# A causal attention with a quantised feed-forward: activations kept by token behind the sum over keys, norms by sums along the row, transposing DMAs, and key constants as one-column matmuls

## The chip, the cores and the metric

The kernel runs on all 8 cores of one Trainium2 chip. Each core computes two of the 16 sequences, nothing passes between cores. The metric is the device time in microseconds of the slowest core.

## The reference, cut to what matters

```python
# X: 16 sequences, T = 2048 tokens, E = 1024
q, k, v = X @ Wq.T + bq, X @ Wk.T + bk, X @ Wv.T + bv
scores = q @ k.T / 32;  scores[i, j > i] = -inf
attn = softmax(scores, axis=-2)                 # over the queries i, for each key j
x = layernorm(X + attn @ v)                     # over E, no gain and bias
h = x
for blk in range(3):                            # w = dequant(q, scale), plus a rank-32 product
    y = h @ w[2*blk].T + bias[2*blk]
    y = gelu(layernorm(y) * gamma + beta)
    h = y @ w[2*blk+1].T + bias[2*blk+1] + h
out = layernorm(x + h)
```

## The kernel before, in words

POOLT is one large SBUF tensor in which every buffer is a range of columns; ps are the 8 PSUM banks, SM a tensor of small columns, CF and CB constants. Every instruction is put into one of five queues (PE, DVE, ACT, POOL, SP) by the Python program in the order in which it is written; a queue runs in that order, and a wait holds all that is behind it. So the order of calls is the schedule. Two counters place work that is not written in line: `group_end(u)` (line 203) counts groups, a group being the matmuls that fill one PSUM bank, and units, a unit being one matmul of 512 columns; `after_groups` (195) runs a function some groups later, and `slots_bg` holds the dequantisation, placed by units.

Banks are taken and given back in turn (`bank_take`, `bank_give`). A bank is given back when DVE or ACT has read it, so PE can run at most 8 groups ahead of the engine that empties them.

1. The product Wq.T Wk is made (128 matmuls, lines 341 to 365), then with it for each sequence H (`h_chunk`), V (`v_chunk`), and a constant for each key (`c_bias`, 569: W's row against the tokens, 32 matmuls in four groups of 32 output rows; `c_columns`, 590: 16 one-row f32 matmuls that turn the row into columns). The softmax is over queries, so a row of the score matrix with the key on the partitions (`s_row`, 618) is normalised along its free dimension, and 1/Z is multiplied into V (`z_row`).
2. `pv_chunk` (678) sums over the keys, by feature: 128 features on the partitions, 512 tokens along the row. The mean of V over features is taken out beforehand (`centre_wv`, `centre_bv`), that of X is added by `load_mr` and four two-row matmuls. The variance is a sum over partitions: squares on ACT, one matmul with a matrix of ones for each (`var_mm`, 683, `var_sum`, 700), then Ln, Exp, a product on POOL (729), and a store to x1s by POOL's queue.
3. The feed-forward part keeps the layout. It works on 4 tiles t of 512 tokens for each sequence g; a stage is y1, y2 or y3 over all 4 tiles, and a tile of a stage is 8 groups of 8 matmuls. `y1` (960): 8 groups, ACT adds the bias (1005), DVE squares (1010), a matmul with ones adds the square to the variance (`stat_mm`, 966, three groups later), then Ln and Exp (980, 982), a product on DVE and Gelu on ACT. `y2` (1026): 8 groups, DVE adds into FH (h in f32), ACT makes the bf16 copy that the next y1 multiplies, and in the second block POOL adds x to h (1052), 512 columns at a time. `y3` (1068) has the tokens on the output partitions; h is added to it in PSUM by 8 matmuls of 128 columns with the unit matrix for each group (1091, 1092), `bn_stats` gives the statistics, ACT writes the output.
4. The order of a sequence is y1, y2, y1, y2, y1, y3. Six weight matrices are dequantised in 48 chunks (`dq_load`, `dq_scale`, `dq_lora`, `dq_finish`) beside the attention, one for each 38.2 units: SP loads a chunk, POOL scales it, PE makes the rank-32 product in two matmuls, DVE adds it, for the even matrices ACT subtracts the mean, POOL's queue stores it. Two buffers hold the chunks.

## Time and profile before

| | |
|---|---|
| time, median of 3 runs | 1379.65 us (1354.38 to 1473.52) |
| profiled execution, span of its slowest core | 1347.5 us |
| the lowest run beside that span | 1354.38 us, 6.9 us around the span |
| spans of the 8 cores | 1335.3 to 1347.5 us |
| mean granted TensorE clock of that core | 0.988 |
| PE busy | 1300.4 us, 97% |
| DVE, ACT, POOL busy | 699.3, 709.7, 383.4 us |
| DMA moved | 196.80 MB, 146 GB/s |

The profile is of one execution that is not one of the three runs; its own device time is not given beside it, so the span is set beside the lowest run. PE is TensorE's matmuls, DVE VectorE, ACT ScalarE, POOL GpSimd; SPq is the queue of DMA issues of SyncE. A matmul row of the timeline gives the start of its first matmul and the time to the modelled end of its last; since the ends overlap the next start, what a group costs is the distance between two starts.

### The profile page before, as it was taken

Reading aid. Unit: us, or ns where it says so; the run is one execution under the profiler, and the core shown is the slowest. Engines: PE = TensorE matmul, PEld = TensorE weight load, DVE = VectorE, ACT = ScalarE, POOL = GpSimd, SP = SyncE. Lnnn points to the kernel's source line nnn. Section 1 sums busy time; section 2 is a strip of 40 time slices with the busy share of each in tenths; the row PEclk is TensorE's granted clock in tenths of the full one; section 3 lists DMA queues with packets and bytes.
Section 4 is the critical chain, followed back from the end, with each engine's and each line's share of the span. In section 5 each row is a group of like instructions: output and inputs, shape, how many; then the busy total and the mean of one; then the engine's idle time right before and its main releaser. Section 6 shows DMA issues by size and latency. Waiting matters only on the chain.

```text
span 1347.5 us, 21063 instructions; the slowest of 8 cores (1335.3 to 1347.5 us)
## 1 busy us (share of the span) xinstructions
PE 1300.4 (97%) x6740; PEld 607.0 (45%) x6740; DVE 699.3 (52%) x1429; ACT 709.7 (53%) x1072; POOL 383.4 (28%) x304
## 2 busy tenths in 40 slices
PE   5999999998989999999999999999999999999998
PEld 2444444443434544444444444445544444444454
...
GB/s 253 187 195 230 178 148 157 245 273 247 293 169 209 128 157 187 218 326 153 63 0 63 1 177 199 1 63 203 250 111 63 1 63 1 167 190 19 1 104 147
DMA packets 71370, 196.80 MB, mean 146 GB/s; under 512 B 6032, under 2 KB 14816, under 8 KB 68192
## 3 DMA queue, kind: packets, MB, share of 16 engines
...
q14 instruction: 49, 0.40, 0.1%
...
## 4 chain that ended last, share of the span: by engine, by line
PE 79%; DMA 7%; DVE 3%; ACT 3%; issue 3%; POOL 2%; SPq 1%; DVEq 0%; ACTq 0%; POOLq 0%
PE ps L217 79%; ACT POOLT L221 3%; DMA weffs<-POOLT 2%; DMA POOLT<-sc_t 2%; DVE POOLT L225 1%; DMA POOLT<-wq 1%; POOL POOLT L729 1%; DMA POOLT<-lb_h 1%; DVE SM L1094 1%; SPq L105 1%; DMA POOLT<-x1s 1%; POOL POOLT L443 1%; DVE SM L234 0%; POOL POOLT L441 0%; ACT L221 0%
## 5 line engine op out<-in xcount | busy, mean ns | idle before, releaser
L217 PE MATMUL ps<-POOLT 128*128 128x512 bf16 (+3 forms) x5600 | 1231.9, 375 | 16.0 <-ACT POOLT L268 5.5
L217 PEld LDWEIGHTS ps<-POOLT 128*128 128x128 bf16 (+1 forms) x5600 | 532.0, 98 | 649.6 <-issue 73.6
L221 ACT ACTIVATE POOLT<-ps,SM 128x512 bf16<-128x512 f32 (+4 forms) x396 | 263.2, 682 | 278.5 <-PE ps L217 181.9
L225 DVE TENSOR_TENSOR POOLT<-POOLT 128x512 bf16<-128x512 bf16 (+2 forms) x456 | 251.9, 590 | 201.3 <-ACT POOLT L221 178.5
L225 DVE TENSOR_TENSOR POOLT<-ps,POOLT 128x512 bf16<-128x512 f32 (+1 forms) x186 | 123.4, 687 | 152.7 <-PE ps L217 111.3
L1052 POOL TENSOR_TENSOR POOLT<-POOLT 128x512 f32<-128x512 f32 x64 | 89.8, 1424 | 353.7 <-DMA POOLT<-x1s 346.1
L221 ACT ACTIVATE POOLT<-POOLT 128x512 bf16<-128x512 f32 (+3 forms) x186 | 125.7, 686 | 120.9 <-DVE POOLT L225 67.4
L221 ACT ACTIVATE POOLT<-POOLT,SM 128x512 bf16<-128x512 f32 (+2 forms) x120 | 109.7, 917 | 132.8 <-DVE SM L228 92.6
L221 ACT ACTIVATE POOLT<-POOLT,CF 128x512 bf16<-128x512 bf16 x192 | 154.9, 808 | 44.3 <-DVE POOLT L225 43.2
L234 DVE SCALAR_TENSOR_TENSOR POOLT<-ps,SM,POOLT 128x512 f32<-128x512 f32 x128 | 96.0, 750 | 81.0 <-PE ps L217 80.4
L443 POOL TENSOR_TENSOR POOLT<-POOLT 128x1024 f32<-128x1024 f32 x48 | 113.0, 2355 | 28.0 <-DMA POOLT<-sc_t 23.7
L217 PE MATMUL ps<-POOLT,CB 128*128 128x512 bf16 (+2 forms) x336 | 98.3, 381 | 15.8 <-ACT POOLT L221 7.6
L441 POOL TENSOR_SCALAR POOLT<-POOLT 128x1024 f32<-128x1024 int32 x48 | 50.2, 1045 | 166.0 <-DMA POOLT<-qw_t 165.7
L105 POOL DMA_DIRECT2D out<-POOLT x28 | 15.0, 535 | 246.0 <-ACT POOLT L221 246.0
L729 POOL TENSOR_TENSOR POOLT<-POOLT 128x1024 f32<-128x1024 f32 x28 | 65.9, 2360 | 33.0 <-ACT POOLT L221 32.8
L633 DVE TENSOR_REDUCE SM<-ps 128x1 f32<-128x512 f32 (+3 forms) x80 | 48.7, 611 | 37.7 <-PE ps L217 37.0
L221 ACT ACT_TABLE_LOAD x49 | 62.9, 1283 | 10.2 <-DVE POOLT L225 3.9
L1094 DVE BATCH_NORM_STATS2 SM<-ps 128x6 f32<-128x512 f32 x64 | 43.7, 693 | 20.7 <-PE ps L217 19.3
L228 DVE TENSOR_SCALAR POOLT<-ps,SM 128x512 bf16<-128x512 f32 (+1 forms) x36 | 26.9, 755 | 47.9 <-PE ps L217 47.4
L217 PEld LDWEIGHTS ps<-POOLT,CB 128*128 128x128 bf16 (+2 forms) x336 | 25.3, 95 | 55.4 <-issue 35.0
L217 PEld LDWEIGHTS ps<-CB,POOLT 128*128 128x128 bf16 x512 | 34.0, 98 | 15.1
L105 POOL DMA_DIRECT2D weffs<-POOLT x48 | 28.3, 590 | 40.8 <-ACT POOLT L221 26.2
...
## 6 DMA issues: line engine op xcount, KB each, us to landing
POOLT<-qw_t SPq DMA_DIRECT2D x48, 512.0 KB, 5.1
POOLT<-sc_t SPq DMA_DIRECT2D x48, 512.0 KB, 6.5
POOLT<-weffs SPq DMA_DIRECT2D x24, 1024.0 KB, 7.7
POOLT<-xt SPq DMA_DIRECT2D x16, 1024.0 KB, 10.7
x1s<-POOLT POOLq DMA_DIRECT2D x16, 1024.0 KB, 8.2
POOLT<-x1s SPq DMA_DIRECT2D x8, 2048.0 KB, 12.3
POOLT<-x1s SPq DMA_DIRECT2D x64, 256.0 KB, 3.4
out<-POOLT POOLq DMA_DIRECT2D x28, 512.0 KB, 4.5
```

Source lines behind the costliest of these rows:

```text
L105: self.items.append((todo, lambda e: e.dma_start(out=out, in_=in_), slot.sem, 16))
L217: return pe.put(lambda e: e.matmul(out, lhsT, rhs, start=start, stop=stop), *after, sig=sig)
L221: return act.put(lambda e: e.activation(out, in_, func, bias=bias, scale=scale, accum_out=acc), *after)
L225: return dve.put(lambda e: e.tensor_tensor(out, a, b, op), *after)
L228: return dve.put(lambda e: e.tensor_scalar(out, a, s1, s2, op0, op1), *after)
L234: return dve.put(lambda e: e.scalar_tensor_tensor(out, a, s, b, op0, op1, accum_out=acc, reverse1=rev), *after)
L441: t = pool.put(lambda e: e.tensor_scalar(q, i32v(a, 1024), 1.0 / 7.5, -1.0, ALU.mult, ALU.add), dq_ld[s][0])
L443: dq_ab[s] = pool.put(lambda e: e.tensor_tensor(q, q, f32v(a + 1024, 1024), ALU.mult), t, dq_ld[s][1])
L633: t = dve.put(lambda e, b=b, lo=lo, n=n: e.tensor_reduce(col(ro + n), ps[b][:, lo:512], AX.X, ALU.max, negate=True), p)
L729: ta = pool.put(lambda e: e.tensor_tensor(r3, r3, rr, ALU.mult), t, *k_r)
L1052: tr = pool.put(lambda e, h=h, q=q: e.tensor_tensor(h, h, FXR[q], ALU.add), kx, hb[o], th)
L1094: tb.append(dve.put(lambda e, b=b, k2=k2, fo=fo: e.bn_stats(sm[:, fo + 6 * k2:fo + 6 * k2 + 6], ps[b][:]), p, *fin_free[i]))
```

## The change

Behind the sum over keys every activation has the tokens on the partitions and the 1024 features along the row.

- `c_part` replaces `c_bias` and `c_columns`: behind each group of H four matmuls of one column (256 in all).
- `pv` makes 128 tokens by 1024 features for each row of keys ib, written after `s_row(ib + 2)`. Sums along the row come from the accumulating form of the DVE instruction and of ACT's Square; mean and 1/std are columns, POOL applies them twice (bf16 to x1b, f32 to x1s), SP stores both 40 units later, and 62 units later loads x for row ib + 8 into the same buffer.
- V, its bias and the even matrices are no longer centred; V's weights come by two casting DMAs.
- A matmul needs the features on the partitions, so each 128 by 1024 bf16 piece (256 KB) is transposed by a DMA of SP (`turn`): 4 for each tile of y1 (behind the norm, ahead of Gelu) and of y2 (behind the cast), 96 + 64 in all; the first y1 of each sequence takes 4 transposing DMAs of 1 MB from x1b.
- 1/std is made on DVE by ten small instructions (`newton`). The two biases of a block are added as rows: BE in y1 by DVE, BO on POOL (`add_bo`), one 128x1024 addition for each piece; in the second block `add_x` loads x by POOL's queue and adds it on POOL.
- y3 has no unit-matrix matmuls; FH is added by DVE.
- Behind y1 of the third block of the first sequence SP issues `load_w(0)`, `load_be(0)`, `load_bo(0)` and the four transposing loads of the second sequence.

```diff
+    def turn(self, slot, out, in_, *after):
+        todo = self._waits(after)
+        slot.n += 16
+        self.items.append((todo, lambda e: e.dma_start_transpose(out=out, in_=in_), slot.sem, 16))
+        return (slot.sem, slot.n)
...
+        def c_part(jc, xs, ft):
+            jt = 4 * jc + ft // 2
+            if jt == 0 and ft == 0:
+                cbank[0] = bank_take()
+            b, fr = cbank[0]
+            for c in range(4 * (ft % 2), 4 * (ft % 2) + 4):
+                p = mm(ps[b][:, jt:jt + 1], XT[xs][c][:, (ft // 2) * 128:(ft // 2 + 1) * 128],
+                       hl[:, 32 + c:33 + c], c == 0, c == EC - 1, k_w, k_x[jc], *fr,
...
-        def c_bias(seq, slots):
...
-        def c_columns(tc):
...
-        def load_mr(seq, ic):
...
-                    p = mm(ps[vb[0]][32 * i:32 * i + 32, :], ones_b[:, 0:32], SQ[q], half == 0,
-                           half == 1, t, *fr, sig=True)
-                    sq_free[q] = p
...
-                mm(ps[vb[0]][:], sum_b, VH, True, False, tl, *fr)
-                p = mm(ps[vb[0]][:], sum_b, VL, False, True, sig=True)
...
-                        p = mm(ps[b][:], ones_b[g:g + 2, :], MR[ic % 2][g:g + 2, :], True, False,
-                               *k_mr[ic % 2], *fr, sig=True)
...
+        def pv(seq, ib):
+            i, q, ic = ib % NR, ib % NHB, ib // 4
+            lo = 128 * (ib % 4)
+            so = S_ST + 8 * ib
+            for h in range(2):
+                hs = slice(h * 512, (h + 1) * 512)
+                b, fr = bank_take()
+                for jt in range(ib + 1):
+                    p = mm(ps[b][:], P(jt, ic, lo, lo + 128), V[jt][:, hs], jt == 0, jt == ib,
+                           k_v[jt], k_p[(jt, ic)], *(fr if jt == 0 else ()), sig=jt == ib)
+                t = v_stt(R[i][:, hs], ps[b][:], 1.0, R[i][:, hs], ALU.mult, ALU.add, p,
+                          k_rl[(seq, ib)], acc=col(so + h))
+                bank_give(b, t)
+                group_end(ib + 1)
+            last_pv[0] = p
+            nm, sq, rs = col(so + 2), col(so + 3), col(so + 4)
+            tm = v_ts(nm, col(so), col(so + 1), -1.0 / E, ALU.add, ALU.mult, t)
+            t = jk_free[0] = a_act(JK, R[i], AF.Square, tm, jk_free[0], bias=nm, acc=sq)
+            t = a_act(rs, sq, AF.Ln, t, k_eps, bias=col(S_EPS), scale=1.0 / E)
+            t = a_act(rs, rs, AF.Exp, t, scale=-0.5)
+            t1 = p_ts(HB[q], R[i], nm, rs, ALU.add, ALU.mult, t, tm, hb_free[q])
+            t2 = p_ts(R[i], R[i], nm, rs, ALU.add, ALU.mult, t1)
+            def store():
+                rows = slice(ib * 128, (ib + 1) * 128)
+                k_xb[(seq, ib)] = hb_free[q] = sp.dma(s_hb[q], x1b[seq, rows, :], HB[q], t1)
+                k_x1[(seq, ib)] = r_free[i] = sp.dma(s_rs[i], x1s[seq, rows, :], R[i], t2)
+            hb_free[q] = t1
+            after_units(40, store)
+            if ib + NR < 16:
+                after_units(62, lambda: load_r(seq, ib + NR))
+            elif seq + 1 < NSEQ:
+                after_units(62, lambda: load_r(seq + 1, ib + NR - 16))
...
+        def load_ht(g, t):
+            k = sp.turn(s_ht[t][0], FHT3[t], x1b[g, t * TT:(t + 1) * TT, :],
+                        *(k_xb[(g, 4 * t + i)] for i in range(4)), *ht_free[t])
+            k_ht[t] = [k] * 4
...
+        def load_bo(n):
+            k_bo[0] = sp.dma(s_bo, BO, fb_h[2 * n + 1], *bo_free[0])
+        def add_bo(t, ts, *after):
+            tok = p_tt(FH[t][:, ts, :], FH[t][:, ts, :], BO, ALU.add, k_bo[0], *after)
+            k_ha[(t, ts)] = tok
+            bo_free[0] = (tok,)
+        def add_x(g, t, ts):
+            q = cnt["xr"] % 2
+            cnt["xr"] += 1
+            rows = slice(t * TT + ts * 128, t * TT + ts * 128 + 128)
+            kx = pool.dma(s_xr[q], FXR[q], x1s[g, rows, :], *xr_free[q])
+            tok = p_tt(FH[t][:, ts, :], FH[t][:, ts, :], FXR[q], ALU.add, kx, k_ha[(t, ts)])
+            xr_free[q] = (tok,)
+            k_ha[(t, ts)] = tok
...
+            load_ht(0, 0)
+            load_w(0)
+            load_be(0)
+            load_ht(0, 1)
+            load_h(0, 0)
+            load_h(0, 1)
...
-                p = mm(ps[sb[0]][:], ones_b, FSQ[q], o == 0, o == EC - 1, tok, *fr, sig=True)
...
-                tl = a_act(FRS[i], ps[sb[0]][:], AF.Ln, p, *frs_free[i], bias=col(S_EPS))
-                bank_give(sb[0], tl)
-                te = a_act(FRS[i], FRS[i], AF.Exp, tl, scale=-0.5)
...
-                    tm = v_tt(FY[t][o], FY[t][o], FRS[i], ALU.mult, te)
...
-                ty = a_act(FY[t][o], ps[b][:], AF.Identity, p, k_fb,
-                           *(fy_free[t] if o == 0 else ()), *late, bias=fbc(w, o))
...
-                tq = v_tt(FSQ[q], FY[t][o], FY[t][o], ALU.mult, ty, fsq_free[q])
...
+            def square(ts, q, tm):
+                jk_free[0] = a_act(FJK, YS[q], AF.Square, tm, jk_free[0],
+                                   bias=col(fo + 8 + ts), acc=col(fo + 12 + ts))
+                sqs.append(jk_free[0])
+            def norm():
+                t1 = newton(fo, 4, *sqs)
+                kt = []
+                for ts, q in enumerate(qs):
+                    tn = v_ts(YS[q], YS[q], col(fo + 8 + ts), col(fo + 20 + ts), ALU.add, ALU.mult,
+                              t1, nms[ts], sqs[ts])
+                    k = sp.turn(s_yt[t][ts], FY3[t][:, :, ts * 128:(ts + 1) * 128], YS[q], tn,
+                                *fy_free[t])
+                    ys_free[q] = (k,)
+                    kt.append(k)
+                def gelu(c):
+                    k_g[t][c] = a_act(FY[t][c], FY[t][c], AF.Gelu, *kt, bias=bet(n, c),
+                                      scale=gam(n, c))
+                after_groups(4, lambda: gel_q.extend([lambda c=c: gelu(c) for c in range(EC)]))
...
+                    b, fr = bank_take()
+                    for c in range(EC):
+                        p = mm(ps[b][:], FHT[t][c][:, ts * 128:(ts + 1) * 128], FW[s][c][:, hs],
+                               c == 0, c == EC - 1, k_fw[w][c], k_ht[t][ts],
+                               *(fr if c == 0 else ()), sig=c == EC - 1)
+                    ty = v_stt(YS[q][:, hs], ps[b][:], 1.0, BE[be][:, hs], ALU.mult, ALU.add, p,
+                               k_be[be], *ys_free[q], acc=col(fo + 2 * ts + h))
+                    bank_give(b, ty)
+                    if h:
+                        tm = v_ts(col(fo + 8 + ts), col(fo + 2 * ts), col(fo + 2 * ts + 1),
+                                  -1.0 / E, ALU.add, ALU.mult, ty)
+                        nms.append(tm)
+                        after_groups(1, lambda ts=ts, q=q, tm=tm: square(ts, q, tm))
+                    group_end(8)
...
-                post()
-                if n == 1:
-                    hb[o] = a_act(FHB[t][o], h, AF.Identity, th, *fhb_free[t],
-                                  bias=col(S_T + 56 + o))
-                else:
-                    hb[o] = a_act(FHB[t][o], h, AF.Copy, th, *fhb_free[t])
...
-                    kx = sp.dma(s_xr[q], FXR[q], x1s[g, t, :, o * 512:(o + 1) * 512],
-                                *xr_free[q])
-                    tr = pool.put(lambda e, h=h, q=q: e.tensor_tensor(h, h, FXR[q], ALU.add),
-                                  kx, hb[o], th)
...
+            def cast(ts, th):
+                q = cnt["hs"] % NHS
+                cnt["hs"] += 1
+                ta = a_act(HS[q], FH[t][:, ts, :], AF.Copy, th, *hs_free[q])
+                k_ht[t][ts] = sp.turn(s_ht[t][ts], FHT3[t][:, :, ts * 128:(ts + 1) * 128], HS[q],
+                                      ta, *ht_free[t])
+                hs_free[q] = (k_ht[t][ts],)
+                add_bo(t, ts, ta, th)
+                if n == 1:
+                    add_x(g, t, ts)
...
+                    hh = FH[t][:, ts, hs]
+                    th = v_tt(hh, ps[b][:], hh, ALU.add, p, k_ha[(t, ts)])
+                    bank_give(b, th)
+                    if h:
+                        after_groups(1, lambda ts=ts, th=th: cast(ts, th))
...
-                    for k in range(4):
-                        c = 4 * h + k
-                        o = ps[b][:, k * 128:(k + 1) * 128]
-                        mm(o, FHI[t][c][:, tsl], eye_b, False, False, k_res[t][c])
-                        p = mm(o, FHB[t][c][:, tsl], eye_b, False, k == 3, k_lo[t][c], sig=k == 3)
-                    bks.append(b)
-                    tb.append(dve.put(lambda e, b=b, k2=k2, fo=fo: e.bn_stats(
-                        sm[:, fo + 6 * k2:fo + 6 * k2 + 6], ps[b][:]), p, *fin_free[i]))
...
+            def close():
+                t1 = newton(fo, 4, *sqs)
+                t1 = v_tt(sm[:, fo + 32:fo + 36], sm[:, fo + 8:fo + 12], sm[:, fo + 20:fo + 24],
+                          ALU.mult, t1, *zs)
+                for ts in range(4):
+                    z = FH[t][:, ts, :]
+                    ta = a_act(z, z, AF.Identity, t1, bias=col(fo + 32 + ts),
+                               scale=col(fo + 20 + ts))
+                    put_out(ts, slice(0, E), ta)
+                fh_free[t] = tuple(outs)
+                if g + 1 < NSEQ:
+                    after_groups(3, lambda: load_h(g + 1, t))
...
+                    load_w(2 * n + 2)
+                    load_be(n + 1)
+                    load_bo(n + 1)
+                elif g == 0:
+                    load_w(0)
+                    load_be(0)
+                    load_bo(0)
+                    for t in range(4):
+                        load_ht(1, t)
...
+                elif g == 0:
+                    load_w(1)
+                    while due:
+                        due.pop(0)[1]()
+        while due:
```

The first place is PE's queue where the feed-forward part has passed from y1 to y3 (before), and its end (after). CB is the constant tensor with the ones and the unit matrix. Before:

```order
L217 MATMUL ps<-POOLT 128x512 x8
L217 MATMUL ps<-CB,POOLT 128x128 x8
L217 MATMUL ps<-POOLT,CB 128x512
L217 MATMUL ps<-POOLT 128x512 x8
L217 MATMUL ps<-CB,POOLT 128x128 x8
```

After:

```order
L218 MATMUL ps<-POOLT 128x512 x24
L218 MATMUL ps<-POOLT 128x256 x8
L218 MATMUL ps<-CB 128x128
L218 MATMUL ps<-POOLT 128x512 x26
L218 MATMUL ps<-POOLT 128x128 x8
L218 MATMUL ps<-CB 128x128
L218 MATMUL ps<-POOLT 128x512 x3162
```

The ones matmul of each y1 group and the 8 short ones of each y3 group are gone: behind the last score row stand 90 matmuls of the sum over keys and the 3072 of the feed-forward part.

The second place is SP's queue from y1 of the third block to the end of y3, first sequence. s1 is PE's count, s2 DVE's, s3 ACT's, s4 POOL's, the others are DMA's. Before:

```order
L105 DMA POOLT<-weffs 128x4x1024 [waits s53,s54,s1]
L105 DMA POOLT<-weffs 128x4x1024
L105 DMA POOLT<-weffs 128x4x1024 [waits s1]
L105 DMA POOLT<-weffs 128x4x1024
L105 DMA POOLT<-x1s 128x4096 [waits s1] x2
```

After:

```order
L111 DMA_TRANSPOSE POOLT<-POOLT 128x8x128 [waits s2] x12
L105 DMA POOLT<-weffs 128x4x1024 [waits s1]
L105 DMA POOLT<-weffs 128x4x1024
L105 DMA POOLT<-fb_h 128x1024
L105 DMA POOLT<-fb_h 128x1024 [waits s4]
L111 DMA_TRANSPOSE POOLT<-x1b 128x8x512 x4
L111 DMA_TRANSPOSE POOLT<-POOLT 128x8x128 [waits s2] x4
L105 DMA out<-POOLT 128x1024 [waits s3] x4
```

The transposes of y1's fourth tile (x4) stand behind the load of BO, which waits for POOL, and behind the four transposing loads.

The third place is ACT's queue at the passage from y1 to y3, same block and sequence. The rows with CF are Gelu; after the change those with POOLT,SM on the left are Square, and `POOLT<-POOLT,SM` the output. Before:

```order
L221 ACTIVATE POOLT<-ps,SM 128x512
L221 ACTIVATE POOLT<-POOLT 128x512
L221 ACTIVATE POOLT<-POOLT,CF 128x512 x4
L221 ACTIVATE POOLT<-ps,SM 128x512 x2
L221 ACTIVATE POOLT<-POOLT,CF 128x512
```

After:

```order
L222 ACTIVATE POOLT,SM<-POOLT,SM 128x1024 [waits s2,s3]
L222 ACTIVATE POOLT<-POOLT,CF 128x512 [waits s100,s101,s102,s103]
L222 ACTIVATE POOLT<-POOLT,CF 128x512
L222 ACTIVATE POOLT,SM<-POOLT,SM 128x1024 [waits s2,s3]
L222 ACTIVATE POOLT<-POOLT,CF 128x512 x2
L222 ACTIVATE POOLT<-POOLT,SM 128x1024 [waits s2]
L222 ACTIVATE POOLT<-POOLT,SM 128x1024 x3
```

The first Gelu of the fourth tile waits for its four transposes, and ahead of the fourth Square of y3's first tile: that Square, and with it `close`, is behind the transposes.

## Rows read from the trace of the kernel before

**Rows 1.** The page's busy time, share of the span and instructions.

```profile
PE 1300.4 (97%) x6740; PEld 607.0 (45%) x6740; DVE 699.3 (52%) x1429; ACT 709.7 (53%) x1072; POOL 383.4 (28%) x304
```

**Rows 2.** Waits of PE: waited for, us in total, times, longest.

```profile
PE ps L217 <- ACT POOLT L221: 10.5, 14, 4.5
PE ps L217 <- DVE POOLT L225: 9.4, 17, 1.8
```

**Rows 3.** PE's timeline from y1 into the stage y2: start, us, operation, count.

```profile
655.89 0.38 PE L217 MATMUL ps<-POOLT,CB 128*128 128x512 bf16 x1 [0.45 <-DVE POOLT L225]
656.11 1.89 PE L217 MATMUL ps<-POOLT 128*128 128x512 bf16 x8
...
657.83 0.38 PE L217 MATMUL ps<-POOLT,CB 128*128 128x512 bf16 x1
...
663.88 57.14 PE L217 MATMUL ps<-POOLT 128*128 128x512 bf16 x264
```

**Rows 4.** PE's timeline in y3 of the first sequence.

```profile
904.24 1.89 PE L217 MATMUL ps<-POOLT 128*128 128x512 bf16 x8
905.97 0.61 PE L217 MATMUL ps<-CB,POOLT 128*128 128x128 bf16 x8
906.42 1.89 PE L217 MATMUL ps<-POOLT 128*128 128x512 bf16 x8
```

**Rows 5.** PE's timeline at the two-column matmuls and at the key constants.

```profile
47.66 3.34 PE L217 MATMUL ps<-HL,POOLT 128*128 128x2 bf16 x128
...
110.53 1.91 PE L217 MATMUL ps<-POOLT,HL 128*32 128x512 bf16 x32
...
123.68 2.21 PE L217 MATMUL ps<-SM,POOLT 1*128 1x1 f32 x16
126.05 3.23 PE L217 MATMUL ps<-SM,POOLT 1*128 1x1 f32 x16
129.21 51.03 PE L217 MATMUL ps<-POOLT 128*128 128x512 bf16 x226
```

**Rows 6.** PE's timeline in a sum over keys: mean and variance matmuls.

```profile
244.55 0.40 PE L217 MATMUL ps<-POOLT,CB 2*128 2x512 bf16 x4
244.88 6.12 PE L217 MATMUL ps<-POOLT 128*128 128x512 bf16 x34
...
252.66 0.40 PE L217 MATMUL ps<-POOLT,CB 128*32 128x512 bf16 x4
252.99 5.27 PE L217 MATMUL ps<-POOLT 128*128 128x512 bf16 x32
```

**Rows 7.** The page's groups: busy us, mean ns, idle before.

```profile
L221 ACT ACTIVATE POOLT<-POOLT,CF 128x512 bf16<-128x512 bf16 x192 | 154.9, 808 | 44.3 <-DVE POOLT L225 43.2
L234 DVE SCALAR_TENSOR_TENSOR POOLT<-ps,SM,POOLT 128x512 f32<-128x512 f32 x128 | 96.0, 750 | 81.0 <-PE ps L217 80.4
L443 POOL TENSOR_TENSOR POOLT<-POOLT 128x1024 f32<-128x1024 f32 x48 | 113.0, 2355 | 28.0 <-DMA POOLT<-sc_t 23.7
```

**Rows 8.** The page's DMA issues: count, KB each, us from issue to landing.

```profile
POOLT<-sc_t SPq DMA_DIRECT2D x48, 512.0 KB, 6.5
POOLT<-weffs SPq DMA_DIRECT2D x24, 1024.0 KB, 7.7
...
x1s<-POOLT POOLq DMA_DIRECT2D x16, 1024.0 KB, 8.2
POOLT<-x1s SPq DMA_DIRECT2D x8, 2048.0 KB, 12.3
POOLT<-x1s SPq DMA_DIRECT2D x64, 256.0 KB, 3.4
out<-POOLT POOLq DMA_DIRECT2D x28, 512.0 KB, 4.5
```

**Rows 9.** DMA issues of the first 110 us, same columns.

```profile
CB<-cb_h ACTq DMA_DIRECT2D x1, 128.0 KB, 7.7
```

**Rows 10.** Groups by form: one of the small DVE instructions on SM.

```profile
L234 DVE SCALAR_TENSOR_TENSOR SM<-SM 128x2 f32<-128x2 f32 x71 | 11.4, 161 | 9.6 <-ACT SM L221 2.1 <-DVE SM L234 0.3
```

849 lines of the change are left out of this document (304 added, 545 removed).

## The prediction

> **What bounds the kernel now.** First I read the page's busy times: PE is busy 97% of the span, no other engine above 53% [rows 1]. Busy says little of pace, so next came PE's waits: ACT and DVE together hold it 19.9 us [rows 2]. What is left is the number of matmuls times their pace, read in PE's timeline from start to start. In y1 a group of eight and its ones matmul take 657.83 - 655.89 = 1.94 us, 0.2156 us for each of nine; 264 in a row take 57.14, the same [rows 3]. So TensorE sets the end, and a matmul of 512 columns taken off it is worth 0.2156 us as long as whoever feeds it keeps up. The change is to be read in two halves: what leaves PE, and what new chains stand behind it.
>
> **What leaves PE.**
> - y1: 192 ones matmuls (2 sequences, 3 blocks, 4 tiles, 8 groups) at 0.2156: 41.4 us.
> - y3: the eight 128-column matmuls of a group take 906.42 - 905.97 = 0.45 us [rows 4]; 64 groups: 28.5 us.
> - Sum over keys: four mean or four variance matmuls take 244.88 - 244.55 = 0.33 us [rows 6]. A chunk has two of each and two matmuls of `var_sum` (0.43): 1.75 us; 8 chunks: 14.0 us. The sum itself has 272 units a sequence in either form.
> - Key constants: 1.91 us for the 32 matmuls and 129.21 - 123.68 = 5.5 us for the columns, twice: 14.8 us [rows 5]. New are 256 matmuls of one column. Nearest is the row of 128 two-column matmuls in 3.34 us, 0.026 us each: 6.7 us. Upper end: the 128-column ones of y3, 0.056 each: 14.3 us. As they stand between full groups I take 10. Net 5 us, between 0.5 and 8.
> - What goes with them: behind the columns 226 matmuls take 51.03 us, 2.3 more than at pace [rows 5], twice; and of the 19.9 us of waits those for the squares, for ACT's subtraction of the mean and for the product ahead of Gelu have no successor of the same kind. I take 13 of them. 18 us.
> Sum: 41.4 + 28.5 + 14 + 5 + 18 = 107 us.
>
> **What hides, and by what.** The DVE addition with a sum along the row takes 0.75 us for 512 columns [rows 7], one a group where before a square and a product stood; 8 in a tile of y1 make 6 us of its 8 x 1.725 = 13.8 us. The norm of four pieces and ten small instructions of 0.16 us [rows 10] bring it to 10 to 12 us: still covered, but DVE is the engine that empties the banks, and if it waits for longer than 8 groups PE stands. Gelu stays (0.81 us for 512 columns, 6.5 us a tile [rows 7]), four Squares of some 1.2 us each, estimated from that row, make 11. `add_bo` costs POOL 2.36 us a piece [rows 7], beneath the 3.45 us in which PE makes one.
>
> **The transposes.** No row of before has one. Per tile of y1 or y2 four of 256 KB are wanted in 13.8 us, one in 3.45 us. From below: the load of 2 MB lands 12.3 - 7.7 = 4.6 us after one of 1 MB would [rows 8], so at the pace of copies 256 KB take 1.15 us. Nearest: a copy of 256 KB lands in 3.4 us from its issue, without overlap, which is just the pace. From above: 128 KB as slow as the constants' load, 7.7 us [rows 9], or 15.4 us for a piece. I take 1.15 to 3.4, because a copy of the same bytes is the nearest thing and they may overlap; then nothing of it is on the path, since y2 asks for tile t 41 us after y1 wrote it. The 15.4 stays as a rival. The Trainium skill ("DMA: Bandwidth & Descriptors", Latency and other measured facts) gives transposing DMAs an effective 261 GB/s, which would be 1.0 us a piece, and its sum is mine. Its page "VectorE: DVE Perf Modes", The three transpose paths, gives 1309 ns for 128x128; were a piece eight of those one after another, it would be 10.5 us, and by that rule the change loses: 192 x 10.5 = 2016 us of feed-forward part, about 2630 us in all. No row here decides between them.
>
> **A wait that is new.** Take the third block of the first sequence, time 0 at the start of y3. Its SP queue holds: load of BO (waits for POOL's last `add_bo` of the y2 before), four transposing loads of 1 MB, then the transposes of y1's tile 3.
> - When is POOL done? In the second block each piece takes POOL an addition of BO, the issue and landing of x (512 KB by its own queue, 4.5 us for `out` [rows 8]) and a second addition: 2.36 + 4.5 + 2.36 + 0.1 = 9.3 us against PE's 3.45. y2 began at -110.4 (64 groups); first addition done at -102.6; the sixteenth at -102.6 + 15 x 9.3 = +37.
> - Four loads of 1 MB: 7.7 + 3 x 4.6 = 21.5, to +58; four pieces behind them 4.6, to +63.
> - ACT's first Gelu of tile 3 waits for that, ahead of the Square that y3's first `close` needs; DVE waits in `close` two groups into y3's second tile and empties no more banks. PE gets 8 groups further: it stops at 18 x 1.725 = +31.
> - It goes on after two Gelus (1.6), a Square (1.2), ten small DVE instructions with their gaps (2.2) and one DVE addition (0.8), 5.8 us: at +69. Loss 38 us.
> Ends: x in 3.4 us and loads at 4.6 a MB give +49 and 18 us; x in 6.5, the loads at 7.7 and the pieces at 3.4 each give +117 and 86 us. The second sequence has no such loads, and its x is there in time: the last piece at +44 against +52.
>
> **Other additions.** In the sum over keys a row of keys takes on average 34 units, 7.4 us. SP waits in each for a store of 512 KB before it issues the load of x, with the chunk loads behind. If that lands as `out` does (4.5 us) and five issues cost half a us each, 7.0 us, it just fits; as slowly as 1 MB (8.2 us) it would be 10.7 and cost 3.3 us in each of 24 rows, 79 us. A chunk has only 27.4 units, 5.9 us, from load to scaling, and the row for such a load says 6.5 already; POOL now carries two more instructions a row, behind ACT's Ln and Exp. I take 20 us (0 to 79). At the start of y1 3.5 MB must land within the 90 units (19.4 us) behind the last score row; at 4.6 us a MB that takes 19: 4 us (0 to 15). The end gains an addition: 2 us.
>
> **Sum.** 1347.5 - 107 + 38 + 20 + 4 + 2 = 1304.5 us of span; with the 6.9 us around it 1311 us. The lowest run shown is 1354.38 and the median 1379.65: 3% below the one, 5% below the other. Two per cent, about 27 us, is what a measurement of this kernel can tell from no change.
>
> **The rivals.**
> - *The queue block does not form* (chance 0.22). POOL's chain is quicker than the `out` row says, or the loads pass quickly; the attention's queues keep up. For: the rows of landing are medians over stretches with more traffic than this one. Against: POOL's two additions alone are 4.7 us of the 9.3, and are rows. Stall 10 instead of 38, 10 instead of 20: 1273 us.
> - *The sum over keys becomes a chain of DMAs* (0.15). For: 6.5 us against 5.9, and SP blocked for a store each row. Against: half of the chunks lie outside. A store that lands in 7.5 us, between `out` and the 1 MB row, makes 10.0 us of a row, 2.6 too much in 24 rows: 63 instead of 20 us, 1354 us, no change.
> - *The transposes set the pace* (0.09). Place: the 192 pieces (160, and 8 loads worth 4 each) on SP's queue. The part then takes 192 times a piece instead of 662 (384 groups of 1.725) + 38 us. Decides from 4.0 us a piece (770 us, 1381, 2% slower); at 5 us 960 and 1571 us. For: the row of 15.4 for small pieces. Against: the bytes are those of a copy of 1.15 to 3.4 us. This is where the second rule of the Trainium skill would lead ("VectorE: DVE Perf Modes", The three transpose paths).
>
> **Chances and range.** Forecast 0.54, the rivals 0.22, 0.15 and 0.09. The forecast's own range from its bounds is 1275 to 1350; with both near rivals 1250 to 1375, which leaves out the slow transposes and the far ends. Faster by over 2%: 0.54 x 0.95 + 0.22 + 0.15 x 0.2 = 0.76; within: 0.14; slower: 0.10.
>
> **What would show it.** Right: PE's groups in y1, y2 and y3 start 1.725 us apart, no short matmuls; one gap of PE of 15 to 60 us in y3's second or third tile of the first sequence, released by DVE; POOL some 9 us for each piece of the second block; one-column matmuls of 26 to 56 ns. Wrong: groups of y1 and y2 at other than 1.725 us with PE waiting for Gelu or DMA (the transposes), gaps of over 2 us in each row of keys (SP's chain), or no gap in y3. The forecast is wrong above all if a 256 KB piece takes over 3.5 us.

## The result, and the profile after

The changed kernel is slower. Its median is 1411.14 us (four runs, 1398.67 to 1485.91) against 1367.02 us for the kernel before (the three runs shown above and a fourth beside this one, 1350.47 to 1473.52); the ratio is 1.042, 95% interval 1.036 to 1.048. This ratio and those below leave out runs in which the cores of one die show a lower clock than the others and take longer, so they are not the ratios of the medians. Forecast were 1311 us, range 1250 to 1375, and 0.10 for slower. It is wrong in size and in sign.

The profiled execution has a span of 1410.8 us (core 4). First the page's busy times and the granted clock over the span in 40 slices, to be read against [rows 1]; the page of before has a mean clock of 0.988 on its core, this one 0.936:

```profile
PE 1213.4 (86%) x5922; PEld 546.0 (39%) x5922; DVE 689.3 (49%) x1735; ACT 564.1 (40%) x920; POOL 595.8 (42%) x394
...
PEclk9899998998999999996899999995799999999996
```

PE's work did shrink, by 1300.4 - 1213.4 = 87.0 us. What it doesn't do is work: it idles 1410.8 - 1213.4 = 197 us, where before it idled 47. The clock falls to 0.5 to 0.7 in two places and in the last slice, and in all three PE stood still or had just done so. So the question is not what PE does but whom it waits for. PE's waits (waited for, us in total, times, longest), to be read against [rows 2]:

```profile
PE ps L218 <- DVE POOLT L235: 112.7, 9, 56.6
PE ps L218 <- ACT POOLT L222: 15.6, 7, 6.6
```

One line of DVE, the addition that empties a bank with a sum along the row, holds 112.7 us in nine waits. PE's timeline of the feed-forward part says where (start, us, operation, count, idle time before it and its releaser):

```profile
566.95 47.22 PE L218 MATMUL ps<-POOLT 128*128 128x512 bf16 x218
621.65 15.50 PE L218 MATMUL ps<-POOLT 128*128 128x512 bf16 x64 [7.48 <-DMA POOLT<-x1b]
651.18 5.72 PE L218 MATMUL ps<-POOLT 128*128 128x512 bf16 x16 [14.04 <-DVE POOLT L235]
676.67 236.31 PE L218 MATMUL ps<-POOLT 128*128 128x512 bf16 x1088 [19.76 <-DVE POOLT L235]
915.72 27.79 PE L218 MATMUL ps<-POOLT 128*128 128x512 bf16 x128 [2.74 <-DVE POOLT L235]
1000.06 39.90 PE L218 MATMUL ps<-POOLT 128*128 128x512 bf16 x176 [56.56 <-DVE POOLT L235]
1045.60 34.11 PE L218 MATMUL ps<-POOLT 128*128 128x512 bf16 x144 [5.64 <-DVE POOLT L235]
1085.02 236.93 PE L218 MATMUL ps<-POOLT 128*128 128x512 bf16 x1088 [5.31 <-DVE POOLT L235]
...
1341.35 29.57 PE L218 MATMUL ps<-POOLT 128*128 128x512 bf16 x128 [5.00 <-DVE POOLT L235]
1374.19 10.52 PE L218 MATMUL ps<-POOLT 128*128 128x512 bf16 x48 [3.26 <-DVE POOLT L235]
```

The two rows of 1088 matmuls are the steady part: 0.217 us a matmul, 1.74 us a group of eight, with no wait in 236 us (before it was 0.2156 and 1.725). There the change does what it promised, and the transposing DMAs keep up. Counted in matmuls, a sequence is 1536 of them and its y3 the last 256, so the rows can be placed. The loss stands at the turns: at the start (7.5 + 14.0 + 19.8 us), in y3 of the first sequence (2.7 + 56.6), in y1 of the second, 64 and 208 matmuls in (5.6 + 5.3), in y3 of the second (5.0 + 3.3, and 0.4 in a row left out here), and at the end, where the last matmul is done at 1384.7 and the span goes on for 26.1 us.

**The wait in y3 of the first sequence.** Here is SP's queue (start, us that the entries hold SP), then the first and the last of 15 such pairs of additions on POOL:

```profile
919.53 1.11 SPq L105 DMA_DIRECT2D POOLT<-weffs  x2
920.69 41.71 SPq L105 DMA_DIRECT2D POOLT<-fb_h  x2
962.45 23.73 SPq L111 DMA_TRANSPOSE POOLT<-x1b  x4
986.59 5.35 SPq L111 DMA_TRANSPOSE POOLT<-POOLT  x4
```

```profile
821.55 4.68 POOL L242 TENSOR_TENSOR POOLT<-POOLT 128x1024 f32<-128x1024 f32 x2 [4.64 <-DMA POOLT<-x1s]
826.18 0.57 POOL L105 DMA_DIRECT2D POOLT<-x1s  x1
...
957.35 4.63 POOL L242 TENSOR_TENSOR POOLT<-POOLT 128x1024 f32<-128x1024 f32 x2 [3.12 <-DMA POOLT<-x1s]
```

This is the queue block that the prediction described: a piece every 9.7 us on POOL ((957.35 - 821.55) / 14), SP held for 41.7 us at the load of BO, then the four transposing loads, then, last, the transposes that Gelu of tile 3 has been waiting for.

**The waits at the start.** SP again, then what DVE and POOL do in the second of the two gaps:

```profile
611.39 12.57 SPq L111 DMA_TRANSPOSE POOLT<-x1b  x2
624.02 1.12 SPq L105 DMA_DIRECT2D POOLT<-weffs  x2
625.40 0.35 SPq L105 DMA_DIRECT2D POOLT<-fb_h  x1
625.80 3.15 SPq L105 DMA_DIRECT2D POOLT<-x1s  x2
629.16 64.11 SPq L111 DMA_TRANSPOSE POOLT<-POOLT  x12
```

```profile
650.34 0.69 DVE L235 SCALAR_TENSOR_TENSOR POOLT<-ps,POOLT 128x512 bf16<-128x512 f32 x1 [32.95 <-DMA POOLT<-POOLT]
...
657.66 2.20 DVE L232 TENSOR_SCALAR SM<-SM 128x4 int32<-128x4 int32 x1
659.96 2.19 DVE L229 TENSOR_SCALAR SM<-SM 128x4 int32<-128x4 int32 x1
...
666.85 4.49 DVE L235 SCALAR_TENSOR_TENSOR SM<-SM 128x4 f32<-128x4 f32 x2
```

```profile
636.79 36.82 POOL L242 TENSOR_TENSOR POOLT<-POOLT 128x1024 f32<-128x1024 f32 x16 [26.10 <-DMA POOLT<-fb_h]
```

Tile 0 was normalised on DVE by 612.7 us, but its transposes stand on SP behind six loads of 7.5 MB in all (the second of the transposing ones, two of W, one of BO, two of h): issued at 629.2, landed at 650.3, 21.1 us later, where such a transpose lands in 3.3 us in the median. The third tile writes its rows into tile 0's buffers, so DVE stands for 32.95 us, and PE with it. Then comes something else. `newton` is nine small instructions (ten only in y3, where `close` adds a product), 0.16 us each by [rows 10]. In the next norm the first takes 0.32 us, seven take 2.2 us each, and the last, behind the end of POOL's run, 0.16: they are slow exactly while POOL runs 16 additions in a row (36.82 / 16 = 2.30 us each). With its four normalisations this norm takes 18.7 us (657.23 to 675.92), the one after it, beside no addition, 4.4.

### The profile page after: what moved, and what is told of

It reads as the page before. It is cut to its first block, busy times and chain, and to the rows that moved or that the text cites. A ratio compares the mean times of both kernels' runs of the same rounds, so it can differ in the third digit from the quotient of the medians.

```text
span 1410.8 us, 19957 instructions; the slowest of 8 cores (1386.0 to 1410.8 us)
## 1 busy us (share of the span) xinstructions
PE 1213.4 (86%) x5922; PEld 546.0 (39%) x5922; DVE 689.3 (49%) x1735; ACT 564.1 (40%) x920; POOL 595.8 (42%) x394
## 4 chain that ended last, share of the span: by engine, by line
PE 49%; DMA 18%; SPq 10%; DVE 9%; issue 6%; ACT 5%; POOL 2%; DVEq 0%; ACTq 0%; POOLq 0%
PE ps L218 49%; DMA x1s<-POOLT 10%; SPq L111 7%; ACT POOLT L222 4%; SPq L105 3%; DMA POOLT<-POOLT 2%; DVE SM L229 2%; DMA weffs<-POOLT 2%; DVE SM L235 2%; DVE POOLT L235 2%; POOL POOLT L242 1%; DVE SM L232 1%; DMA x1b<-POOLT 1%; DMA POOLT<-wq 1%; DVE POOLT L229 1%
## 5 line engine op out<-in xcount | busy, mean ns | idle before, releaser
L218 PE MATMUL ps<-POOLT 128*128 128x512 bf16 (+4 forms) x5504 | 1209.3, 382 | 162.0 <-DVE POOLT L235 112.7
L242 POOL TENSOR_TENSOR POOLT<-POOLT 128x1024 f32<-128x1024 f32 x176 | 411.0, 2352 | 475.8 <-DMA POOLT<-x1s 181.6
L222 ACT ACTIVATE POOLT<-POOLT,SM 128x1024 bf16<-128x1024 bf16 (+3 forms) x220 | 248.4, 1148 | 277.9 <-DVE SM L229 232.9
L226 DVE TENSOR_TENSOR POOLT<-ps,POOLT 128x512 bf16<-128x512 f32 (+1 forms) x296 | 196.2, 687 | 256.3 <-PE ps L218 166.6
L235 DVE SCALAR_TENSOR_TENSOR POOLT<-ps,POOLT 128x512 bf16<-128x512 f32 (+1 forms) x312 | 207.3, 689 | 134.2 <-PE ps L218 95.2
L222 ACT ACTIVATE POOLT<-ps,SM 128x512 bf16<-128x512 f32 (+3 forms) x112 | 71.0, 640 | 298.7 <-PE ps L218 151.7
L229 DVE TENSOR_SCALAR SM<-SM 128x1 f32<-128x1 f32 (+2 forms) x250 | 69.8, 279 | 152.1 <-ACT POOLT L222 127.3
L239 POOL TENSOR_SCALAR POOLT<-POOLT,SM 128x1024 bf16<-128x1024 f32 x64 | 76.6, 1197 | 72.3 <-DVE SM L232 26.4
L222 ACT ACTIVATE POOLT<-POOLT 128x1024 bf16<-128x1024 f32 x64 | 66.7, 1051 | 78.2 <-DVE POOLT L226 67.5
L229 DVE TENSOR_SCALAR POOLT<-ps,SM 128x512 bf16<-128x512 f32 x32 | 23.7, 749 | 60.3 <-PE ps L218 60.3
L229 DVE TENSOR_SCALAR POOLT<-POOLT,SM 128x1024 bf16<-128x1024 bf16 (+1 forms) x100 | 48.1, 542 | 3.0
L222 ACT ACTIVATE SM<-SM 128x1 f32<-128x1 f32 x73 | 18.1, 248 | 15.4 <-DVE SM L946 8.8
```

The source lines that it names most:

```text
L218: return pe.put(lambda e: e.matmul(out, lhsT, rhs, start=start, stop=stop), *after, sig=sig)
L222: return act.put(lambda e: e.activation(out, in_, func, bias=bias, scale=scale, accum_out=acc), *after)
L226: return dve.put(lambda e: e.tensor_tensor(out, a, b, op), *after)
L229: return dve.put(lambda e: e.tensor_scalar(out, a, s1, s2, op0, op1), *after)
L235: return dve.put(lambda e: e.scalar_tensor_tensor(out, a, s, b, op0, op1, accum_out=acc), *after)
L239: return pool.put(lambda e: e.tensor_scalar(out, a, s1, s2, op0, op1), *after)
```

## The experiments

All start from the changed kernel. The ratio is to the kernel before, beside which each ran; the changed kernel's own is 1.042. 0.01 is some 13.5 us. Dots in a code extract stand for lines that are not shown.

**BO late.** What holds SP in y3 is made of two pieces, the load of BO and the four transposing loads; each is taken away alone.

```
-                    load_bo(0)
                     for t in range(4):
                         load_ht(1, t)
+                    after_groups(24, lambda: load_bo(0))
```

> The changed kernel with one edit: the load of BO for the second sequence leaves its place ahead of the four transposing loads and is issued 24 groups into y3 of the first sequence. My theory: PE's gap of 56.6 us there is a queue block, first SP waiting 41.7 us for POOL's last addition, then 23.7 us of the four transposing loads. With BO out of the way SP issues tile 3's transposes at about +30 instead of +71 (from the start of y3), and the gap falls from 56.6 to 12 to 22 us; the time falls by 35 to 45 us, to about 1372. Rival (the transposes themselves, or full DMA rings, keep tile 3 late): the gap stays over 45 us and the time over 1400.

Measured: 1395.86 us, ratio 1.021 (1.008 to 1.034), so 0.021 or 28 us better, short of the 35 to 45 expected. PE's gap fell from 56.6 to 25.7 us (expected 12 to 22), but a new one of 18.7 stands behind it:

```profile
972.25 40.99 PE L218 MATMUL ps<-POOLT 128*128 128x512 bf16 x172 [25.69 <-DVE POOLT L235]
1031.94 268.33 PE L218 MATMUL ps<-POOLT 128*128 128x512 bf16 x1208 [18.70 <-DVE POOLT L235]
```

```profile
1008.15 27.66 POOL L242 TENSOR_TENSOR POOLT<-POOLT 128x1024 f32<-128x1024 f32 x12 [33.40 <-DMA POOLT<-fb_h]
```

```profile
1010.63 2.19 DVE L232 TENSOR_SCALAR SM<-SM 128x4 int32<-128x4 int32 x1
```

That SP's wait at BO makes half of the gap is shown: moving one load halves it. The edit has its price: a later BO lets POOL's additions for the next sequence bunch up to twelve, and the norm that falls among them is slow again, as at the start.

**Transposing loads late.** The other piece.

```
                     load_bo(0)
-                    for t in range(4):
-                        load_ht(1, t)
+                    after_groups(4, lambda: [load_ht(1, t) for t in range(4)])
```

> The changed kernel with one edit: the four transposing loads of 1 MB for the second sequence go behind tile 3's transposes (issued 4 groups into y3), the load of BO stays. By my theory the block is made of two pieces, 41.7 us of waiting for POOL and 23.7 us of the four loads on SP; this takes out only the second. Gap 56.6 to 30 to 38 us, time down by 18 to 26 us, about 1389. If the loads are the whole block, the gap nearly vanishes (1355); if they are nothing, no change (1411).

Measured: gap 38.8 us instead of 56.6, 17.8 less (a gap of 30 to 38 and 18 to 26 us of time were forecast); 1416.34 us, ratio 1.037 (1.023 to 1.051), which is not told apart from 1.042. The transposes of y1 of the next sequence now find SP busy, and gaps of 13.4 and 7.5 us stand there where one of 5.3 was. So the loads are the smaller part of the block, and taking them away there alone mostly moves the wait.

**Start re-queued.**

```
         for t in (2, 3):
             load_ht(0, t)
-        load_w(1)
         load_bo(0)
-        for t in (2, 3):
-            load_h(0, t)
+        def rest():
+            load_w(1)
+            for t in (2, 3):
+                load_h(0, t)
+        after_groups(11, rest)
...
-                            if g == 0 or t < 2:
+                            if t < 2:
...
```

So POOL's additions for tiles 2 and 3 are written later too, each tile's just ahead of its y1.

> The changed kernel with the start of the feed-forward part re-queued: W of y2 and the two 2 MB loads of h of tiles 2 and 3 are issued 11 groups in, behind tile 0's transposes, instead of ahead of them; POOL's additions for tiles 2 and 3 follow. Theory: the idle 14.0 and 19.8 us of PE there come from tile 0's transposes, ready on DVE at 612.7 us but issued at 629 and landed at 650 behind 7 MB, and from POOL's 16 additions in a row, during which each small DVE instruction takes 2.2 us instead of 0.16. Expected: both gaps fall to under 6 us in sum, the 7.5 us ahead of them stays, the time falls by 25 to 35 us, about 1381. Rival (DVE's and ACT's own work in y1 is too much for the first tiles): the gaps stay, 1405 or more.

Measured: 1403.3 us, ratio 1.032 (1.021 to 1.044), which overlaps that of the changed kernel (1.036 to 1.048). The gap of 14.0 us is gone, the one of 19.8 has become 26.8, in sum 7 us less instead of the 28 forecast. Half of the theory holds (the queue), the other not: the order alone doesn't keep POOL's 16 additions away from a norm. They now start at 632.0 and run for 37.4 us, across the whole second norm.

**x of later rows loaded later.**

```
-                after_units(62, lambda: load_r(seq, ib + NR))
+                after_units(92, lambda: load_r(seq, ib + NR))
...
```

> The changed kernel with one number changed: a row's x for eight rows later is loaded 92 units after its sum over keys instead of 62, so 52 units behind the store that it waits for. Theory: PE's gaps in the first sequence's attention (together about 30 us between 236 and 358 us) come from SP waiting at that load for a 512 KB store, 7 to 11 us a row, with the loads of quantized weights behind it. Expected: these gaps fall under 10 us in sum, time down 15 to 25 us, about 1391. Rival (the weights' loads and POOL are slow by themselves): gaps stay, time down by less than 5.

Measured: 1405.31 us, ratio 1.024 (1.012 to 1.036). The changed kernel's chain of work shows the place, one landing of x1s after the other (start, us):

```profile
236.90 11.37 DMA x1s<-POOLT
249.31 11.40 DMA x1s<-POOLT
261.66 8.07 DMA x1s<-POOLT
```

With the later load PE's gaps of over 1.5 us in the stretch from 230 to 370 us, six with 27.8 us in sum, are two with 13.1 (under 10 were expected; the trace is of the execution of 1425.08 us). One number in the schedule is worth 0.018, 24 us by the ratios, but the intervals just touch: anything from nothing to 0.036 fits them. The gaps gave back 14.7 us.

**Additions gated behind the norms.** In the first block POOL's additions are put behind norms 0 to 2.

```
+                for _ in range(6 if t == 2 else 5):
+                    if todo_bo:
+                        t0, s0 = todo_bo.pop(0)
+                        add_bo(t0, s0, k_fh[t0], tn)
...
-                    for t in range(4):
-                        for ts in range(4):
-                            if g == 0 or t < 2:
-                                add_bo(t, ts, k_fh[t])
+                    todo_bo[:] = [(t, ts) for t in range(4) for ts in range(4)]
...
```

> The changed kernel with one edit: in the first block POOL's 16 additions of BO are not queued together but behind the norms of tiles 0 to 2 (5, 5 and 6), each batch waiting for that norm's last DVE instruction. Theory: while POOL runs an addition, a DVE instruction that has only operands in SBUF doesn't finish until that addition ends (2.2 us instead of 0.16 us in the stretch from 657 to 674 us of the changed kernel), so a norm costs 20 us; PSUM readers are not held. Expected: the small instructions of the second norm back at 0.16 to 0.2 us, the gap of 19.8 us under 5, those of 5.6 and 5.3 us in y3 and y1 down by 2 to 5 each; time down 18 to 28 us, about 1388. Rival (the small instructions are slow from DMA traffic in SBUF, POOL has nothing to do with it): they stay over 1 us and the time over 1403.

Measured: the norm at 657 us is back at its speed, and the gap of 19.8 us at 6.7 (under 5 were expected):

```profile
657.07 0.17 DVE L232 TENSOR_SCALAR SM<-SM 128x4 int32<-128x4 int32 x1
...
662.08 30.19 PE L218 MATMUL ps<-POOLT 128*128 128x512 bf16 x128 [6.72 <-DVE POOLT L235]
```

POOL's instructions are what slows DVE's small ones: it is the same norm, at the same time, with the same DMAs on SP's queue about it. For the time nothing can be said. Beside this run and the next three the kernel before ranged from 1350.8 to 1577.6 us, so no ratio is given for them; this one's median is 1419.35, its profiled span 1405.8 against 1410.8. The 13 us won there went elsewhere: the y3 gap is 60.0 us, and in y1 of the second sequence one of 9.0 stands where 5.3 was.

**Additions cut in four.** The same 16 additions as 64 of 256 columns.

> The changed kernel with POOL's additions of BO cut in four of 256 columns each. If a small DVE instruction is held until the POOL instruction in progress ends, its 2.2 us in the stretch behind the first norm falls to 0.6 to 0.8 us with POOL's duration, and the gap of 19.8 us to some 6 us. If it is held by traffic or by POOL's whole queue, it stays at 2.2 us.

Measured: at this place something that neither side had. One small instruction is held to the end of POOL's whole run (641.63 + 43.58 = 685.2), on all eight cores, for 21.8 to 24.6 us, and the gap grows from 19.8 to 30.0 us (two runs, 1418.62 and 1439.46 us):

```profile
660.65 24.59 DVE L229 TENSOR_SCALAR SM<-SM 128x4 f32<-128x4 f32 x1 [5.72 <-ACT POOLT L222]
685.34 0.17 DVE L232 TENSOR_SCALAR SM<-SM 128x4 int32<-128x4 int32 x1
```

```profile
641.63 43.58 POOL L242 TENSOR_TENSOR POOLT<-POOLT 128x256 f32<-128x256 f32 x64 [26.71 <-DMA POOLT<-fb_h]
```

Nearly everywhere else in the same trace the first number came out. Beside POOL's later runs of 256-column additions (16 in a row here) a small instruction is held for about one addition, 0.57 to 0.62 us in this norm:

```profile
1050.74 0.58 DVE L232 TENSOR_SCALAR SM<-SM 128x4 int32<-128x4 int32 x1
```

**x of the second block a piece ahead.** `add_x`'s load of piece p + 1 is issued before the additions of piece p.

> The changed kernel with one edit: in the second block POOL issues the load of a piece's x one piece ahead. Theory: POOL's chain of 8.2 us a piece (two additions of 2.35 and the landing of x) falls to some 5.3 us, so the last addition ends before y3 begins, the load of BO isn't held, and of the 56.6 us gap the 41.7 of waiting go; the four transposing loads stay ahead of tile 3's transposes. Expected: POOL about 5.3 us a piece, gap 15 to 27 us (as with BO late, 25.7), time down 30 to 40 us, about 1377. Rival (POOL isn't what holds BO): gap over 50 us.

Measured: gap 17.7 us, inside the 15 to 27; profiled span 1378.2 us; five runs from 1379.74 to 1518.92, median 1396.34. POOL takes 5.98 us a piece (855.26 to 861.23 for one) instead of 9.7, where 5.3 were expected, has its last addition done at 906.9, before y3, and SP isn't held at BO any more. What stays is the four loads, 27.3 us of SP from 930.4 on. Here the cause of SP's wait is taken away rather than moved, and no new gap behind it followed: the profiled span is 32.6 us shorter.

**Five edits together.** The later x at 92 units, the start, the gated additions, the transposing loads late, x a piece ahead, and with them the last normalisation of tile 2 interleaved with tile 3's at the very end.

> Five edits together: x of eight rows later loaded at 92 units, start re-queued, additions gated behind the norms, transposing loads behind tile 3's transposes, x of the second block one piece ahead, and the last normalisation of tile 2 of the second sequence interleaved with tile 3's. Theory: nothing but queue order and the hold of DVE by POOL stands between the changed kernel and its shorter PE work. From 1411: attention -20, start -34, y3 of the first sequence -60, the end -8, the slower clock behind the gaps -8: about 1281, between 1265 and 1310, faster than before by 4 to 7%. Rival (the chains only move, DVE and ACT bind next): 1340 or more.

Measured: 1352.5 us (1335.92 to 1353.84), beside 1367.85 for the kernel before, whose lowest was 1350.8. Some 60 us of the loss are back, not the 130 expected: the time is in the region that the rival named (1340 or more, the chains only move). The y3 gap is gone. Left are 8.9, 8.1 and 4.6 us in the attention, eight gaps of 2.7 to 6.3 us with 34 us in sum in the feed-forward part, each released by DVE, 16.4 us in the second sequence's y1, where SP waited for a load of h whose buffer was still being stored, and 20 us between the last matmul and the end.

**Plain copies instead of transposes.** What does a transposing DMA itself cost?

```
-                    k = sp.turn(s_yt[t][ts], FY3[t][:, :, ts * 128:(ts + 1) * 128], YS[q], tn,
+                    k = sp.dma(s_yt[t][ts], FY3[t][:, :, ts * 128:(ts + 1) * 128],
+                               YS[q].rearrange("p (c t) -> p c t", t=128), tn,
...
```

The same is done to y2's and to the eight loads of 1 MB.

> The changed kernel with all 168 transposing DMAs made plain copies of the same bytes (so the matmuls of the feed-forward part work on activations that are not transposed: that part of the computation is left out). Tells the transposes' own price from the queue order. By my theory a transpose costs only SP's time of issue (1.3 us a piece, 5.9 us for 1 MB, against some 0.4 us for a copy): in the steady blocks nothing changes (1.74 us a group); the y3 gap falls from 56.6 to 30 to 36 us (41.7 of waiting for POOL stay), the gaps at the start from 41 to 20 to 30 us; time down 30 to 50 us, about 1370. Rival (transposes set the pace or crowd the rings): more than 70 us off. If copies give under 10 us, the transposes' issue time isn't in the gaps.

Measured: 1388.43 us, ratio 1.030 (1.026 to 1.034), so 0.012 or 16 us less for 168 of them, well under the 30 to 50 expected. The big gap is 45.2 us instead of 56.6 (expected 30 to 36), those at the start 36.2 us in sum instead of 41.3 (20 to 30). Copies of 256 KB land in 4.0 us (median of the page's row), the transposes of 256 KB in 3.3:

```profile
POOLT<-POOLT SPq DMA_DIRECT2D x160, 256.0 KB, 4.0
```

```profile
DMA to landing us min/median/max: 3.0/3.3/21.1
```

The rival that the transposes set the pace is out. With copies the kernel still is 3% slower than before; most of the loss isn't in what the transposes do, and the next run tests whether it is in what they stand behind.

**Six edits, with copies.** The queue edits all at once, x at 140 units, and the load of h at the turn of the sequences behind the next sequence's first norm.

> As the run with plain copies (the feed-forward part works on activations that aren't transposed: that part is left out), with the queue edits of the five-edit run and two more: x of eight rows later at 140 units, and the load of h of tile 3 of the second sequence 12 groups behind its last normalisation, nothing flushed between the sequences. Copies alone stood at 1.030 of the kernel before. Theory (queue order and the hold of DVE behind POOL make up what the changed kernel lost): the gaps of 45.2, 21.4 and 9.4 us go, the one of 16.4 us that the five-edit run had left in the second sequence's y1 too; 70 to 100 us off the copies' 1388, a ratio of 0.96 to 0.98. Rival (something else binds, DVE or ACT by their work): over 0.99.

Measured: 1311.63 us (1301.9 to 1325.23), ratio 0.971 (0.961 to 0.982), 77 us below the copies alone (79 by the ratios). That is faster than the kernel before; whether by over 2% the interval leaves open. Gaps of the feed-forward part over 3 us:

```profile
636.65 224.58 PE L218 MATMUL ps<-POOLT 128*128 128x512 bf16 x896 [6.24 <-DVE POOLT L235]
864.86 126.17 PE L218 MATMUL ps<-POOLT 128*128 128x512 bf16 x576 [3.63 <-DVE POOLT L235]
994.74 29.65 PE L218 MATMUL ps<-POOLT 128*128 128x512 bf16 x128 [3.71 <-DVE POOLT L235]
1028.11 182.28 PE L218 MATMUL ps<-POOLT 128*128 128x512 bf16 x832 [3.73 <-DVE POOLT L226]
1214.08 15.66 PE L218 MATMUL ps<-POOLT 128*128 128x512 bf16 x64 [3.69 <-DVE POOLT L235]
1233.67 67.46 PE L218 MATMUL ps<-POOLT 128*128 128x512 bf16 x304 [3.93 <-DVE POOLT L235]
```

None is left of 56, 20 or 14 us. Both numbers came out as the theory had them: what stands behind what, with the hold of DVE, made up the loss against the kernel before. Not all that PE waits for is gone: in the profiled execution (span 1319.3, PE busy 1233.6) it still idles 85.7 us, where before it idled 47; 10.4, 3.9 and 7.0 us of it are gaps in the attention, 18.2 the end. The run computes something else than the kernel (no transposes); with transposes these last two edits weren't run. An estimate for that, from 1311.6 and the 16 us between copies and transposes, is 1328 us.

**The same, stores and x on ACT's queue.**

> The run before, with the attention's stores of both forms of a row and the loads of x issued by ACT's queue instead of SP's. Theory: what is left of the attention's waits is SP's in-order queue; a ratio 0.005 to 0.01 lower. Rival: they are DMA bandwidth (DMA share 0.75 there), or ACT now waits for the stores: equal or up to 0.01 higher.

Measured: 1328.82 us, ratio 0.979 (0.968 to 0.990), against 0.971 (0.961 to 0.982). The intervals overlap, so no gain is seen, and the attention keeps gaps of 6.6, 6.9, 3.2 and 7.0 us. That speaks against SP's order as what is left there, but doesn't rule it out, since ACT may now lose by waiting for its stores what SP gains. Whether it is that, bandwidth or POOL wasn't settled.

**Additions cut in two, with copies.**

> Plain copies, with POOL's additions of BO cut in two of 512 columns (1.2 us each). With 1024 columns each small DVE instruction of a norm was held 2.2 us, about one POOL instruction; with 256 columns the first was held 24.6 us, to the end of POOL's whole run of 64. If DVE gets a turn between POOL instructions wherever POOL has a gap, 512 columns give some 1.2 us each; if short instructions leave it none, one is held to the end of the run, 15 to 25 us. Either way the gap stays 15 to 30 us.

Measured: one small instruction held for 18.8 us, again to the end of POOL's run (630.78 + 39.06 = 669.8) and on all eight cores (17.7 to 20.5 us), gap 23.7 us (one run, 1391.24 us):

```profile
651.05 18.82 DVE L229 TENSOR_SCALAR SM<-SM 128x4 f32<-128x4 f32 x1 [5.31 <-ACT POOLT L222]
```

```profile
630.78 39.06 POOL L242 TENSOR_TENSOR POOLT<-POOLT 128x512 f32<-128x512 f32 x32 [21.56 <-DMA POOLT<-fb_h]
```

Beside POOL's later runs, of three and of eight additions, the small instructions take some 1.12 us each, about one addition. So both of the expected outcomes occur in one trace, and what decides between them stays open.

## Why the prediction was wrong, by its own steps

- *What leaves PE*, 107 us: right. Of it some 94 should show as busy time and 13 as waits. Busy time fell by 87.0, after 15.4 us had been given back by pace, so what left was 102 us of busy time, somewhat more than forecast; the 13 can't be told apart from the new waits. The 15.4: from y1's start (128 matmuls before 614.17, so 586.6) to the last matmul PE is busy 678 us, where 384 groups of 1.725 would take 662.4. They are mostly in the rows behind the gaps (4 of them are in the two steady stretches). In 1045 to 1051 us, behind the gap of 5.6 us, the granted clock is 0.50, which is the lower level of 1.2 GHz, and the 18 groups from 1045.60 on take 34.11 us instead of 31.1. The prediction had no term for it. The one-column matmuls were 0.026 us each, the lower end.
- *The transposes* hide: right. No wait in two stretches of 236 us, and plain copies gained 16 us in all. The rival against it (0.09) is out. The sign that was to say wrong "above all", a piece of over 3.5 us, did not come (it landed in 3.3), and the forecast was wrong all the same.
- *The sum over keys*, 20 us: right in size and in mechanism. y1 begins at 586.6; before it began at 601.2. 14.6 us earlier, where the steps give about 12; and up to there PE idles 51 us, before 32. SP does wait for a store in most rows, 154.9 us in 22 waits, and 92 instead of 62 units took back half of the gaps.
- *A wait that is new*, 38 us, forecast range 18 to 86: the mechanism was right in each link, the size wasn't. y3 begins at 909.5 us (two groups before the gap that ends at 915.72). POOL's piece took 9.7 and not 9.3 us, and its first addition was done at -93 and not -103, since it waited for BO's own load; so the last came at +53 and not +37. The four loads took 23.7 instead of 21.5. PE stopped at +34 (forecast +31) and went on at +90.5 (forecast +69). The gap was 56.6, with 2.7 ahead of it 59.3: 21 too little. The second sequence's y1, for which the forecast had no term, has 5.6 and 5.3 us: there tile 0's transposes were issued at 1061.2 us, behind a load of h that SP could not issue before 1060.7, and DVE, which waited for them, went on at 1071.7. In the second sequence's y3, said to have none, stand 8.7 us.
- *Start of the feed-forward part*, 4 us: this is the step that failed in kind. It asked only whether the 3.5 MB of y1's inputs land in time (PE waited 7.5 us for that). It didn't ask what stands behind them on SP's queue. Tile 0's transposes free buffers that the third tile needs, they were put behind 7.5 MB of loads, and POOL's 16 additions ran beside the norm. 41.3 us instead of 4.
- *What hides, and by what* put "ten small instructions of 0.16 us" into each norm [rows 10] (they are nine). In the kernel before none of the 71 instructions of that row ran beside one of POOL's additions, so the row was of another situation. Beside POOL they were 2.2 us. The trace of before could have told: there an instruction on SM that takes 0.18 us at 129.73 took 1.41 beside an addition, to the addition's end:

```profile
455.45 1.41 DVE L231 TENSOR_SCALAR SM<-SM 128x16 f32<-128x16 f32 x1
```

```profile
454.48 2.34 POOL L443 TENSOR_TENSOR POOLT<-POOLT 128x1024 f32<-128x1024 f32 x1 [0.21 <-DMA POOLT<-sc_t]
```

That mis-sized cost is some 14 of the 19.8 us at the start (7 x 2.0), 3.7 of the 5.6, 3.5 of the 5.0 and 2.1 of the last 3.3.
- *The end*, 2 us: the last matmul of before was done 6.8 us ahead of the end, of after 26.1, so it cost 19. In before the last row reads

```profile
1340.13 0.61 PE L217 MATMUL ps<-CB,POOLT 128*128 128x128 bf16 x8
```

and in the changed kernel ACT and DVE stand so:

```profile
1385.99 4.63 ACT L222 ACTIVATE POOLT<-POOLT,SM 128x1024 f32<-128x1024 f32 x4 [2.79 <-DVE SM L226]
```

```profile
1392.62 0.16 DVE L235 SCALAR_TENSOR_TENSOR SM<-SM 128x1 f32<-128x1 f32 x1 [6.61 <-ACT SM L222]
```

DVE comes out of tile 2's norm and waits for ACT, which has four normalisations of tile 2 to do first; then the last tile's four rows drain one after another at 4.7 us each. With the interleaving of the five-edit run 20 us were left, so 6 came back.

The account: 1304.5 of forecast span, + 37 at the start, + 21 and + 9 in the two y3, + 11 in the second y1, + 17 at the end, + 15 of slower pace, - 2 in the attention, makes 1412.5, against 1410.8. Nothing large is missing. So the step that failed most is the start (4 us for 41.3), which saw the landings and not the queue; next come the wait in y3 (38 for 59.3), the end (2 for 19), the pace and the second y1, which had no term. The signs of the terms held; the range was too narrow, because the bounds of the start and of the end were set by landings alone and not by what is queued behind what.

That the six edits with copies came to 1311.6 us, just the forecast, is chance. The forecast held 38 us for the stall in y3 and 20 for the attention, and the edits took out the stall and part of the rest. With neither term the same arithmetic gives 1347.5 - 107 + 4 + 2 + 6.9 = 1253 us, an estimate that no run here came near.
